# A graph network on one core: the second layer's sums wait by a loaded count for just the edge tiles they read

## Chip, cores and metric

The kernel runs on 1 core of one Trainium2 chip. The metric is device time in microseconds (us) of one execution; lower is better.

## What is computed

Two graph layers, each with a residual and a layer norm, over 6250 nodes of 128 features and 206250 edges that are sorted by destination:

```
x = layernorm(x + L0(x, w1, w2, a, src, dst))     # attention, 8 heads of 16
x = layernorm(x + L1(x, edge_weight, src, dst))
# L1:
msgs     = x[src] * edge_weight[:, None]
enhanced = segment_sum(msgs, dst)
counts   = maximum(segment_sum(edge_weight, dst), 1e-8)
enhanced = enhanced / counts[:, None]
mask     = counts > 1e-8
L1       = x * (1 - 0.3 * mask) + enhanced * (0.3 * mask)
```

The change is in L1, the second layer: for each edge the row x[src] is fetched, and the rows of all edges that end in one node are summed with their weights.

## The kernel before

**Steps, batches, groups, laps.** Edges are cut into 1612 edge tiles of 128 (`ET`), nodes into 49 node tiles of 128 (`NT`). A *step* pairs one edge tile with one node tile; since the edges are sorted, the steps walk along both, and where an edge tile reaches over the border of a node tile it has two steps. So the step of node tile n reads edge tile (step - n). There are 1664 steps (`NS`). Four steps are a batch (`B` = 4), four batches a group (`J` = 4, 16 steps, `K`), four groups a lap (`RING` = 4): 416 batches, 104 groups, 26 laps. The edge tiles come in batches of four too, 403 of them (`EB`), 25 whole laps (`E_LAPS`). The edge tiles' rows lie in a ring of 64 places (`rows`), one lap, at the tile's number modulo 64.

**The second layer's engines.**
- GpSimd gathers rows: `gather` issues 4 indirect DMAs per batch (L509), one for each edge tile, with row numbers from `idx_g`, a ring of four groups. Before batch b it waits until the sums of batch b - 4 are done (L507), which is the bound that holds for every node tile (`BEHIND` = 3).
- TensorE: `sums1` loads the 16 places of a group (`places`, L728), waits for a batch of rows (`rows_in`), for the one-hot weights `S` (`S1_ready`) and multiplies (L750). After each batch it does a part of a *share*.
- A share replaces a gather: the last batch of each odd group, number 2m + 1, is not gathered but computed as one-hot picks times the whole table `x1_parts`, 49 node tiles x 4 matmuls, spread over the eight batches of groups 2m - 1 and 2m (`share`, L769). The first `SHARED` = 48 such batches are shared.
- VectorE, `weave1`: converts row numbers three groups ahead (`next_idx1`, L1382), adds the sums of each step into the accumulators (`add1`, L1428), makes the next group's weights `S` (`flag1`, L1407) and the even picks (`pick`, L1401), and takes half of a finished share (L1418).
- ScalarE, `weave1`: copies a share's source numbers (`make_id`, L895), makes the odd picks (L913, L916) and takes the other half of the share (L902).
- SyncE: `bring_shared` brings the source numbers of each share (L419), into one of two buffers, as soon as the one before in that buffer has been copied (`id_made`). It has nothing else to do in this stretch.

Each engine runs its own program. `groups1` writes out lap 0, then loops over laps 1 to `FULL_LAPS` - 1 = 22 (four groups a turn, L281 is the loop's arithmetic and branch), then writes out the last 12 groups; GpSimd loops to lap 23.

After the last sum, `final1` on VectorE scales, mixes and takes the norms' statistics, in seven chunks; GpSimd merges the seven chunks of `x1_parts` (L521) after its last gather and then makes six of the seven products (L527); ScalarE writes the norm, SyncE brings the output out.

Of the kernel before, what the change touches and what calls it, by code (L numbers as in the profile page):

```python
# [30 lines left out]
def graph_kernel(nc, x, src, dst, edge_weight, w1, w2, a, out):  # L31
    fp32, bf16, i32, i16, u8, fp32r = mybir.dt.float32, mybir.dt.bfloat16, mybir.dt.int32, mybir.dt.int16, mybir.dt.uint8, mybir.dt.float32r
    ALU, ACT, AX = mybir.AluOpType, mybir.ActivationFunctionType, mybir.AxisListType
    ds = bass.ds

    P = 128
# [32 lines left out]
    BEHIND = -((B - 1 - RING * K + NT - 1) // B + 1)  # L69
    assert ET % B == 0 and BEHIND > 0 and ET % P and ET // P == SM - 1  # L70
    assert NG % RING == 0 and BLOCKS * XB <= RING * K
    SHARED = (E_LAPS - 1) * RING // 2
    FULL_LAPS = E_LAPS - 2
    PARTS = 2 * J
    CUTS = [NT * i // PARTS for i in range(PARTS + 1)]
    OHS = 7
# [16 lines left out]
    with ctx:  # L93
        def sb(name, shape, dt=fp32):
            return ctx.enter_context(nc.sbuf_tensor(name, shape, dt))
# [24 lines left out]
        ends_at = sb("ends_at", [P, SM])  # L120
        node_tile_row = sb("node_tile_row", [1, NS + K], u8)
        place_bytes = sb("place_bytes", [1, NS], u8)
        edge_tile_col = sb("edge_tile_col", [P, SM], i32)
        first_node = sb("first_node", [P, SM])

# [7 lines left out]
        acc_at = -(-nc.sbuf_base // ALIGN) * ALIGN  # L133
        acc = sb("acc", [P, NA, 2, WX])

        idx_g = sb("idx_g", [P, RING, K], i32)
        rows = sb("rows", [P, RING * K, WX])
        S = sb("S", [P, RING * K, P])
        logits = sb("logits", [P, RING, HEADS, K])
# [99 lines left out]
        high_made, low_made, id_made, even_pick, odd_square, odd_pick, pick_used, share_half, share_rows = sems(  # L239
            "high_made low_made id_made even_pick odd_square odd_pick pick_used share_half share_rows")  # L240
        shared_in = [sem("shared_in0"), sem("shared_in1")]

        fin_merged, fin_small, fin_w, fin_x, fin_stats, fin_var, fin_std, fin_inv, fin_rs, fin_done = (
            [sem(f"{n}{rnd}") for rnd in range(2)] for n in
# [28 lines left out]
        def early(G, n):  # L273

            return isinstance(G[0], int) and number(G) < n

        def groups(engine, one, laps=NG // RING):

            for g in range(RING):
                one((0, g))  # L280
            with engine.Fori(0, laps - 1) as it:  # L281
                base = engine.snap(it + 1)
                for step in range(RING):
                    one((base, step))

        def groups1(engine, one):

            groups(engine, one, FULL_LAPS)
            for g in range(FULL_LAPS * RING, NG):
                one((0, g))  # L290

        def is_shared(G, j):

            return G[1] % 2 == 1 and j == J - 1 and not (isinstance(G[0], int) and half(G) >= SHARED)

# [34 lines left out]
        def _(sp):  # L330
# [76 lines left out]
            sp.wait_ge(raw_zero, 1)  # L407
            sp.dma_start(src_raw[0:rest, whole, :], edge_rows[whole * P:ET, 0:P]).then_inc(raw_in, 16)

            def bring_shared(G):  # L410

                if G[1] % 2 == 0:
                    if isinstance(G[0], int) and half(G) >= SHARED:
                        return
                    buf = G[1] // 2 % 2
                    if not early(G, 4):
                        sp.wait_ge(id_made, half(G) - 1)
                    first = half(G) * (2 * J * B) + (2 * J - 1) * B
                    sp.dma_start(shared_src[:, buf, :].rearrange("p (o k e) -> p o k e", o=1, k=B),  # L419
                                 edge_rows[ds(first, B), 0:P].rearrange("(o k) e -> o k e", o=1).to_broadcast([P, B, P])) \  # L420
                        .then_inc(shared_in[buf], 16)

            for rnd, (table, done) in enumerate(((x1_rows, x1_out), (out, out_done))):
                if rnd == 1:
                    groups1(sp, bring_shared)
                for c in range(CHUNKS):
                    sp.wait_ge(fin_done[rnd], (c + 1) * CT)
                    t0, t1 = c * CT, (c + 1) * CT
                    if rnd == 1 and c == CHUNKS - 1:
                        t1 = FULL_N  # L430
                    sp.dma_start(table[t0 * P:t1 * P, :].rearrange("(t p) c -> p t c", p=P), x_sb[:, t0:t1, :]).then_inc(done, 16)
# [5 lines left out]
        def _(pool):  # L437
# [50 lines left out]
            for rnd, (table, width, arrived, ready, used) in enumerate((  # L488
                    (hi_rows, WX, rows_in, idx_ready, sums_ps), (x1_rows, C, rows_in, idx1_ready, sums1_ps))):
                if rnd == 1:  # L490
                    pool.wait_ge(U_ready, NS // B)
                    pool.memset(src_raw[:, SM - 1, :], 0).then_inc(raw_zero, 1)
                    pool.wait_ge(added, NS)
                    final0()
                    pool.wait_ge(turned_ps, 1)
                    pool.memset(acc1, 0.0).then_inc(acc1_zero, 1)
                    pool.wait_ge(x1_out, 16 * CHUNKS)

                def gather(G, batches=J):
                    pool.wait_ge(ready, number(G) + 1)  # L500
                    for j in range(batches):
                        if rnd == 1 and is_shared(G, j):
                            continue
                        if not early(G, RING):

                            pool.wait_ge(used, number(G) * (2 * J) + 2 * (j + (1 - RING * J if rnd == 0 else -BEHIND)))
                            pool.sem_inc(passed_by["pool"], 1)  # L507
                        for k in range(j * B, j * B + B):
                            pool.indirect_dma_start(rows[:, slot(G) + k, 0:width], None, table,  # L509
                                                    bass.IndirectOffsetOnAxis(ap=idx_g[:, slot(G) // K, k:k + 1], axis=0)) \  # L510
                                .then_inc(arrived[slot(G) // K][j], 16)

                if rnd == 0:
                    groups(pool, gather)
                else:
                    groups(pool, gather, E_LAPS - 1)
                    for b in range((E_LAPS - 1) * RING * J, EB, J):
                        gather((0, b // J), min(J, EB - b))
            pool.wait_ge(pick_used, SHARED * NT)
            for c in range(CHUNKS):  # L520
# [12 lines left out]
        def _(pe):  # L533
# [192 lines left out]
            def places(G):  # L726

                _, words = nc.values_load_multi_w_load_instructions(  # L728
                    place_bytes.bitcast(i32)[0:1, ds(number(G) * (K // WORD), K // WORD)], [mybir.EngineType.PE],
                    min_val=0, max_val=2 ** 30, skip_runtime_bounds_check_because="four numbers modulo RING * K, a byte each")  # L730
                place_of[:] = unpack(words, RING * K - 1, "a number modulo RING * K")


            def sums1(G):
                places(G)
                for j in range(J):
                    if is_shared(G, j):
# [39 lines left out]
                share((0, -1), j)  # L777
            pe.wait_ge(ones_set, 1)
            pe.wait_ge(place_made, 3)
            groups1(pe, sums1)  # L780


# [171 lines left out]
        def _(dve):  # L954
# [46 lines left out]
            dve.tensor_scalar(first_node[:, :], first_node[:, :], float(P), None, ALU.mult).then_inc(pre, 1)  # L1001
            dve.tensor_scalar(node_tile_row[:, 0:NS], node_tile_wide, float(NT), None, ALU.min).then_inc(node_tiles_ready, 1)
            dve.wait_ge(node_tiles_ready, 2)
            dve.tensor_copy(node_tile_wide, edge_tile_row).then_inc(place_made, 1)
            dve.memset(hj[:, NT:NA, :], 0.0).then_inc(fills, 1)
            dve.memset(src_idx[:, NS:NS + 3 * K], 0).then_inc(fills, 1)
# [372 lines left out]

            def next_idx1(G):  # L1380

                dve.tensor_copy(idx_g[:, slot(G) // K, :], src_tile[:, ds(number(G) * K, K)]).then_inc(idx1_ready, 1)  # L1382

            def next_local1(G):
                at = ds(number(G) * K, K)
# [107 lines left out]
```

## Time and profile before

| | |
|---|---|
| median of 3 runs | 4201.24 us (4192.03 to 4204.4) |
| profiled execution | 4199.2 us, span 4197.4 us |
| mean granted TensorE clock | 0.938 of full |
| first layer and its norm | to about 2279 us |
| second layer: first to last gather | 2279.3 to 4104.9 us |
| busy in the span: TensorE, VectorE, ScalarE, GpSimd | 3369.0, 3234.2, 2758.7, 3092.6 us |

A profile is one execution. Times of its rows are counted from the span's start. A share of the span mixes the two layers, which have different limits, so rows of the second layer alone are read below. Engine names in rows: PE is TensorE's matmuls, PEld its weight loads, DVE VectorE, ACT ScalarE, POOL GpSimd, SP SyncE; a q behind the name (PEldq, DVEq, SPq) is the engine's sequencer. An idle time in square brackets is the engine's own before the row, with what ended it. `hj` is the memory in which the second layer's accumulators `acc1` lie, and `ST`, `weighted` and `logits` are reused for a share's numbers.

### The profile page before, as it was taken

How to read it: one execution, taken by the hardware profiler on the slowest of the kernel's cores; microseconds unless marked ns; L12 is line 12 of the kernel's file. 1: busy time of each engine (PE TensorE's matmuls, PEld its weight loads, DVE VectorE, ACT ScalarE, POOL GpSimd, SP SyncE). 2: the span in 40 equal slices, each digit the busy share in tenths (PEclk: the TensorE clock that was granted, in tenths of full speed). 3: DMA queues.
4: the chain of work that ended last, by engine and by line, in shares of the span. 5: the costliest groups of instructions: out<-in, count | busy, mean ns of one | idle time of the engine just before them, and what ended most of it. 6: DMA issues, size and time to landing. Idle time of an engine off the chain costs nothing.

```text
span 4197.4 us, 110553 instructions
## 1 busy us (share of the span) xinstructions
PE 3369.0 (80%) x23918; PEld 3076.3 (73%) x23919; DVE 3234.2 (77%) x10223; ACT 2758.7 (66%) x5730; POOL 3092.6 (74%) x3139
## 2 busy tenths in 40 slices
PE   6877777777777777777773999999999999999953
PEld 4766666666666666666663989888898989898942
DVE  5777777777777777777778878888787878787857
ACT  4655555555555555555555988888898989898812
POOL 6777777777777777777764777777777777777773
PEclk8999999999999999999996999999999999999955
DMA  7322222222222222222221222222222222222221
GB/s 156 64 59 59 59 59 59 58 58 59 58 58 58 58 58 58 59 58 58 58 57 55 60 60 59 59 56 59 60 59 59 59 60 59 60 59 59 51 53 39
DMA packets 223821, 253.68 MB, mean 60 GB/s; under 512 B 101041, under 2 KB 172722, under 8 KB 223458
## 3 DMA queue, kind: packets, MB, share of 16 engines
q0 software_dynamic: 99520, 211.68, 21.9%
q1 hardware_dynamic: 123938, 38.78, 3.9%
q14 instruction: 333, 2.73, 0.2%
q8 instruction: 30, 0.49, 0.0%
HBM read 238.61 MB, written 14.02 MB: 60 GB/s over the span
## 4 chain that ended last, share of the span: by engine, by line
POOL 37%; PE 26%; issue 23%; DVE 7%; DMA 4%; DVEq 2%; ACT 1%; POOLq 1%; SPq 0%; ACTq 0%
POOL rows L509 37%; PE psU L769 15%; PE psP L750 7%; DMA rows<-x_rows,idx_g 2%; PE psP L680 1%; DMA rows<-hi_rows,idx_g 1%; DVE hj L1428 1%; DVE picks L1401 1%; DVE S L1407 1%; PE psU L627 1%; PE psU L631 1%; ACT x_sb L946 1%; DVEq L1428 1%; DVE acc L1183 0%; ACT picks L916 0%
## 5 line engine op out<-in xcount | busy, mean ns | idle before, releaser
L509 POOL DMA_INDIRECT rows<-hi_rows,idx_g x1664 | 1615.5, 971 | 512.3 <-issue 494.4
L509 POOL DMA_INDIRECT rows<-x_rows,idx_g x1420 | 1394.2, 982 | 446.4 <-issue 413.2
L769 PE MATMUL psU<-x_parts,picks 128*128 128x256 f32 x9408 | 1247.9, 289 | 61.2 <-DVE picks L1401 58.6
L769 PEld LDWEIGHTS psU<-x_parts,picks 128*128 128x128 f32 x9408 | 1171.5, 194 | 71.0 <-issue 58.8
L627 PE MATMUL psU<-rows,ident 128*128 128x272 f32 x1664 | 493.2, 420 | 396.5 <-DMA rows<-hi_rows,idx_g 377.3
L916 ACT ACTIVATE picks<-picks,one_col 128x512 fp32r<-128x512 f32 x1152 | 742.9, 708 | 0.0
L750 PE MATMUL psP<-rows,S 128*128 x3328 | 578.7, 312 | 182.0 <-DVE hj L1428 79.8
L1407 DVE TENSOR_SCALAR S<-psC,neg_local_g,weight_g 128x128 f32<-128x128 f32 x1680 | 677.4, 404 | 0.1
L1428 DVE TENSOR_TENSOR hj<-hj,psP 128x129 f32 x1664 | 473.2, 284 | 256.8 <-PE psP L750 205.3
L750 PEld LDWEIGHTS psP<-rows,S 128*128 128x128 f32 x3328 | 482.6, 205 | 253.3 <-issue 233.1
L627 PEld LDWEIGHTS psU<-rows,ident 128*128 128x128 f32 x1664 | 291.3, 195 | 505.7 <-DMA rows<-hi_rows,idx_g 302.8
L811 ACT ACTIVATE S<-neg_iota,neg_local_g 128x128 f32<-128x128 f32 x1680 | 531.4, 386 | 125.8 <-DVE neg_local_g L1045 117.5
L680 PE MATMUL psP<-rows,S 128*128 128x136 f32 x3328 | 516.6, 296 | 93.3 <-DVE acc L1183 88.5
L680 PEld LDWEIGHTS psP<-rows,S 128*128 128x128 f32 x3328 | 447.3, 198 | 125.6 <-DVE acc L1183 108.6
L1068 DVE SCALAR_TENSOR_TENSOR weighted<-psU,a_relu 128x512 f32<-128x512 f32 x416 | 286.2, 688 | 321.8 <-PE psU L631 314.1
L913 ACT ACTIVATE picks<-weighted,neg_node_id 128x512 fp32r<-128x512 f32 x576 | 396.8, 717 | 179.2 <-PE psU L769 173.3
L631 PEld LDWEIGHTS psU<-hj,ST 128*128 128x128 f32 x3328 | 452.8, 192 | 33.7
L1183 DVE TENSOR_TENSOR acc<-acc,psP 128x136 f32 x1664 | 436.5, 284 | 44.5 <-DVE acc L1183 17.6
L631 PE MATMUL psU<-hj,ST 128*128 x3328 | 458.3, 281 | 0.0
L913 ACT ACTIVATE picks<-logits,neg_node_id 128x512 fp32r<-128x512 f32 x576 | 385.1, 714 | 29.0 <-PE psU L769 25.8
L822 ACT ACTIVATE ST<-psT 128x512 f32<-128x512 f32 x417 | 243.3, 584 | 158.8 <-PE psT L606 98.3
L1172 DVE TENSOR_TENSOR rows<-rows 128x512 f32<-128x512 f32 x416 | 283.4, 682 | 74.8 <-issue 74.8
(173 smaller groups left out, 3317.9 us busy)
## 6 DMA issues: line engine op xcount, KB each, us to landing
rows<-hi_rows,idx_g POOLq DMA_INDIRECT x1664
rows<-x_rows,idx_g POOLq DMA_INDIRECT x1420
starts<-starts_flat SPq DMA_DIRECT2D x832, 8.0 KB
starts<-starts_flat SPq DMA_DIRECT2D x832, 0.1 KB
ST<-edge_rows SPq DMA_DIRECT2D x48, 256.0 KB
through<-through_flat SPq DMA_DIRECT2D x208, 0.5 KB
hi_rows<-rows SPq DMA_DIRECT2D x12, 272.0 KB, 3.9
x_rows<-x_sb SPq DMA_DIRECT2D x7, 448.0 KB, 3.0
```

The source lines that it names most:

```text
L509: pool.indirect_dma_start(rows[:, slot(G) + k, 0:width], None, table, bass.IndirectOffsetOnAxis(ap=idx_g[:, slot(G) // K, k:k + 1], axis=0)) \
L627: pe.matmul(U[:, 2 * i:2 * i + 2, 0:WX], ident[:, :], rows[:, s0 + 2 * i:s0 + 2 * i + 2, :], start=True, stop=True, skip_group_check=True)
L631: mm = pe.matmul(U[:, k, 0:WX], ST[:, j % 2, k * P:k * P + P], hj[:, ds(tile_of[j * B + k], 1), :], start=False, stop=True, skip_group_che ...
L680: mm = pe.matmul(psP[i][:, e * 256:e * 256 + WX], S[:, slot(Q) + k, :], rows[:, slot(Q) + k, :], start=True, stop=True)
L750: mm = pe.matmul(psP[i][:, e * 256:e * 256 + W1], S[:, slot(G) + k, :], rows[:, ds(place_of[k], 1), 0:W1], start=True, stop=True)
L769: mm = pe.matmul(U[:, e, :], picks[:, t % OHS, e * P:e * P + P], x1_parts_r[:, t, :, :].rearrange("p h c -> p (h c)"), start=(t == 0 and e ...
L811: op = act.activation(S[:, s0 + k, :], neg_iota[:, :], ACT.Square, scale=-1.0, bias=neg_local_g[:, parity(G), j * B + k:j * B + k + 1])
L913: act.activation(picks[:, t % OHS, :], shared_id[buf % 2], ACT.Square, bias=neg_node_id[:, t:t + 1]).then_inc(odd_square, 1)
L916: act.activation(picks[:, t % OHS, :], picks[:, t % OHS, :].bitcast(fp32), ACT.Relu, scale=-1.0, bias=one_col[:, :]) \
L1183: dve.tensor_tensor(at, at, psP[k // 2 % 2][:, k % 2 * 256:k % 2 * 256 + width], ALU.add).then_inc(done, 1)
L1407: op = dve.tensor_scalar(S[:, slot(G) + k, :], psC[:, 0:P], neg_local_g[:, parity(G), k:k + 1], weight_g[:, parity(G), k:k + 1], ALU.is_eq ...
L1428: dve.tensor_tensor(at, at, psP[k // 2 % 2][:, k % 2 * 256:k % 2 * 256 + W1], ALU.add).then_inc(added1, 1)
```

## The change

- `sums1` no longer waits for the rows of its own batch. A byte per batch is loaded, `LEAD` less a quarter of the node tile of the batch's last step (`leads`; `LEAD` = 13), and TensorE waits until `rows_upto` has reached the batch's number + 1 + that byte. So it waits for just the edge tiles that it reads.
- SyncE keeps that count: `report_rows` waits for each batch of edge tiles in order, gathered or shared, and adds one. `rows_upto` starts at 13. SyncE brings a share's numbers from the same loop, two shares ahead.
- TensorE gets an added semaphore increment (`passed_by["pe"]`) after each of these waits, and a second load for each group.
- VectorE makes the bytes in the setup (two small operations).
- `idx_g` holds two laps. To address it, VectorE's and GpSimd's loops get a body of two laps (`double_groups`, `double_groups1`).
- `SHARED` goes from 48 to 50, `FULL_LAPS` from 23 to 24.

```diff
-    SHARED = (E_LAPS - 1) * RING // 2
-    FULL_LAPS = E_LAPS - 2
+    SHARED = E_LAPS * RING // 2
+    FULL_LAPS = E_LAPS - 1
+    LEAD = NT // B + 1
+    assert FULL_LAPS % 2 == 0
...
+        lead_bytes = sb("lead_bytes", [1, NS // B], u8)
...
-        idx_g = sb("idx_g", [P, RING, K], i32)
+        idx_g = sb("idx_g", [P, 2 * RING, K], i32)
...
+        def double_groups(engine, one, laps):
+
+            for g in range(2 * RING):
+                one((0, g))
+            with engine.Fori(0, laps // 2 - 1) as it:
+                base = engine.snap(it * 2 + 2)
+                for step in range(2 * RING):
+                    one((base, step))
+
+        def double_groups1(engine, one):
+
+            double_groups(engine, one, FULL_LAPS)
+            for g in range(FULL_LAPS * RING, NG):
+                one((0, g))
...
-            def bring_shared(G):
-
-                if G[1] % 2 == 0:
-                    if isinstance(G[0], int) and half(G) >= SHARED:
-                        return
-                    buf = G[1] // 2 % 2
-                    if not early(G, 4):
-                        sp.wait_ge(id_made, half(G) - 1)
-                    first = half(G) * (2 * J * B) + (2 * J - 1) * B
...
+            def bring_shared(target, buf):
+
+                first = target * (2 * J * B) + (2 * J - 1) * B
...
+            def report_rows(G):
+
+                if G[1] % 2 == 0 and not (isinstance(G[0], int) and half(G) + 2 >= SHARED):
+                    sp.wait_ge(id_made, half(G) + 1)
+                    bring_shared(half(G) + 2, G[1] // 2 % 2)
+                for j in range(J):
+                    if isinstance(G[0], int) and number(G) * J + j >= EB:
+                        continue
+                    if is_shared(G, j):
+                        sp.wait_ge(share_rows, half(G) + 1)
+                    else:
+                        sp.wait_ge(rows_in[slot(G) // K][j], (lap(G) + (NG // RING + 1)) * (16 * B))
+                    sp.sem_inc(rows_upto, 1)
...
-                    groups1(sp, bring_shared)
+                    bring_shared(0, 0)
+                    bring_shared(1, 1)
+                    sp.sem_inc(rows_upto, LEAD)
+                    groups1(sp, report_rows)
...
-                    groups(pool, gather, E_LAPS - 1)
-                    for b in range((E_LAPS - 1) * RING * J, EB, J):
+                    double_groups(pool, gather, FULL_LAPS)
+                    for b in range(FULL_LAPS * RING * J, EB, J):
...
+            def leads(G):
+
+                _, words = nc.values_load_multi_w_load_instructions(
+                    lead_bytes.bitcast(i32)[0:1, ds(number(G), 1)], [mybir.EngineType.PE],
+                    min_val=0, max_val=2 ** 30, skip_runtime_bounds_check_because="LEAD less four leads of at most LEAD, a byte each")
+                return unpack(words, LEAD, "a step's edge tile is behind it by at most its node tile")
+
             def sums1(G):
                 places(G)
+                rest = leads(G)
                 for j in range(J):
-                    if is_shared(G, j):
-                        pe.wait_ge(share_rows, half(G) + 1)
-                    elif not (isinstance(G[0], int) and number(G) * J + j >= EB):
-
-                        without = SHARED // 2 if G[1] % 2 == 1 and j == J - 1 else 0
-                        pe.wait_ge(rows_in[slot(G) // K][j], (lap(G) + (NG // RING + 1 - without)) * (16 * B))
+                    pe.wait_ge(rows_upto, number(G) * J + (j + 1) + rest[j])
+                    pe.sem_inc(passed_by["pe"], 1)
                     pe.wait_ge(S1_ready, number(G) * J + (j + 1))
...
+            leads = node_tile_wide.rearrange("o (b k) -> o b k", k=B)[:, :, B - 1]
+            dve.tensor_scalar(leads, leads, B.bit_length() - 1, None, ALU.logical_shift_right).then_inc(leads_made, 1)
+            dve.wait_ge(leads_made, 1)
+            dve.tensor_scalar(lead_bytes[:, :], leads, -1.0, float(LEAD), ALU.mult, ALU.add).then_inc(leads_made, 1)
...
-            groups1(dve, weave1)
+            double_groups1(dve, weave1)
```

## Rows read from the trace of the kernel before

**Rows 1.** The page: the span, and the shares' matmuls (busy us, mean ns | idle before).
```profile
span 4197.4 us, 110553 instructions
...
L769 PE MATMUL psU<-x_parts,picks 128*128 128x256 f32 x9408 | 1247.9, 289 | 61.2 <-DVE picks L1401 58.6
```
**Rows 2.** Busy time by stretch: length, then us (instructions) of PE, PEld, DVE, ACT, POOL; clock.
```profile
3850.00:4000.00 150.00, 139.37 (x1093) 133.53 (x1092) 124.32 (x402) 132.21 (x209) 114.72 (x116) 0.98 0.21 53
...
4050.00:4105.00 55.00, 22.48 (x87) 19.58 (x88) 26.42 (x97) 0.00 (x0) 41.59 (x45) 0.50 0.21 53
```
**Rows 3.** Two lines (ns, first and last start): the sums; the gathers, idle before.
```profile
L750 PE MATMUL psP<-rows,S x3328: 271/275/579, 2299.6 to 4152.3; 128*128 x196
...
L509 POOL DMA_INDIRECT rows<-x_rows,idx_g x1420: 940/945/2337, 2279.3 to 4104.9; - x178
...
  PE psP L750: 18.0, 59
```
**Rows 4.** The gathers' line by stretch: 22 laps of the loop; the end without shares.
```profile
2372.50:3958.00 1585.50, 1210.23 (x1232) 0.96 0.23 59
4055.00:4105.00 50.00, 37.81 (x41) 0.50 0.21 53
```
**Rows 5.** TensorE's waits from 2300 to 3990: us, times, longest.
```profile
PE psP L750 <- DMA rows<-x_rows,idx_g: 20.3, 23, 1.4
```
**Rows 6.** The loops' branches (L281) from 3010 to 3024, TensorE's and VectorE's sequencer.
```profile
L281 PEldq COMPARE_BRANCH  x1: 215/215/215, 3010.1 to 3010.1; - x1
...
L281 DVEq COMPARE_BRANCH  x1: 63/63/63, 3011.4 to 3011.4; - x1
L281 DVEq FUSED_REGOPS  x1: 98/98/98, 3016.1 to 3016.1; - x1
```
**Rows 7.** TensorE's matmuls in order of time around and after that jump.
```profile
3011.41 1.55 PE L750 MATMUL psP<-rows,S 128*128 x8
...
3021.45 5.42 PE L769 MATMUL psU<-x_parts,picks 128*128 128x256 f32 x24
3026.71 1.06 PE L750 MATMUL psP<-rows,S 128*128 x8
...
3083.09 1.56 PE L750 MATMUL psP<-rows,S 128*128 x8
```
**Rows 8.** The last gather, the merges, the sums of its batch, and a stall.
```profile
4104.92 0.94 POOL L509 DMA_INDIRECT rows<-x_rows,idx_g  x1 [0.30 <-issue]
...
4105.88 14.46 POOL L521 TENSOR_TENSOR x_sb<-x_parts 128x896 f32<-128x896 f32 x7
...
4108.20 2.08 PE L750 MATMUL psP<-rows,S 128*128 x8 [2.77 <-DMA rows<-x_rows,idx_g]
...
4114.72 5.66 DVE L1382 CAST idx_g<-src_idx 128x16 int32<-128x16 int16 x1
```
**Rows 9.** The last sums, the first scaling, the second chunk's mixing.
```profile
4147.47 3.89 PE L750 MATMUL psP<-rows,S 128*128 x12 [0.20 <-issue]
...
4154.14 0.19 DVE L1279 TENSOR_SCALAR rows<-hj 128x49 f32<-128x49 f32 x1
...
4161.68 1.89 DVE L1316 SCALAR_TENSOR_TENSOR x_sb<-x_sb,rows 128x128 f32<-128x128 f32 x7
```
**Rows 10.** TensorE's sequencer: a load, register operations, a semaphore increment (ns: min/median/max).
```profile
L728 PEldq TENSOR_LOAD <-place_bytes x4: 328/332/334, 2526.2 to 2577.7; - x4
...
L750 PEldq ALU_OP  x112: 36/36/36, 2517.7 to 2587.4; - x112
...
L624 PEldq EVENT_SEMAPHORE  x314: 51/51/51, 99.9 to 2184.9; - x157
```
**Rows 11.** The first share's numbers: brought, and copied.
```profile
2276.17 23.23 SPq L419 DMA_DIRECT2D ST<-edge_rows  x4
...
2281.19 0.63 ACT L895 ACTIVATE weighted<-ST 128x512 f32<-128x512 int32 x1 [4.46 <-DMA ST<-edge_rows]
```
**Rows 12.** VectorE in the setup.
```profile
46.64 0.23 DVE L1021 CAST weighted<-S 128x128 f32<-128x128 int32 x1 [2.19 <-DMA S<-edge_rows,edge_tile_col]
```

More of the change, by code:

```diff
@@ L241, in graph_kernel @@
         shared_in = [sem("shared_in0"), sem("shared_in1")]
+        leads_made, rows_upto = sems("leads_made rows_upto")
         fin_merged, fin_small, fin_w, fin_x, fin_stats, fin_var, fin_std, fin_inv, fin_rs, fin_done = (
@@ L408, in _ @@
             sp.dma_start(src_raw[0:rest, whole, :], edge_rows[whole * P:ET, 0:P]).then_inc(raw_in, 16)
-            def bring_shared(G):
-                if G[1] % 2 == 0:
-                    if isinstance(G[0], int) and half(G) >= SHARED:
-                        return
-                    buf = G[1] // 2 % 2
-                    if not early(G, 4):
-                        sp.wait_ge(id_made, half(G) - 1)
-                    first = half(G) * (2 * J * B) + (2 * J - 1) * B
-                    sp.dma_start(shared_src[:, buf, :].rearrange("p (o k e) -> p o k e", o=1, k=B),
-                                 edge_rows[ds(first, B), 0:P].rearrange("(o k) e -> o k e", o=1).to_broadcast([P, B, P])) \
-                        .then_inc(shared_in[buf], 16)
+            def bring_shared(target, buf):
+                first = target * (2 * J * B) + (2 * J - 1) * B
+                sp.dma_start(shared_src[:, buf, :].rearrange("p (o k e) -> p o k e", o=1, k=B),
+                             edge_rows[ds(first, B), 0:P].rearrange("(o k) e -> o k e", o=1).to_broadcast([P, B, P])) \
+                    .then_inc(shared_in[buf], 16)
+            def report_rows(G):
[10 more added lines that the diff above has]
+                    sp.sem_inc(rows_upto, 1)
             for rnd, (table, done) in enumerate(((x1_rows, x1_out), (out, out_done))):
                 if rnd == 1:
-                    groups1(sp, bring_shared)
+                    bring_shared(0, 0)
+                    bring_shared(1, 1)
+                    sp.sem_inc(rows_upto, LEAD)
+                    groups1(sp, report_rows)
                 for c in range(CHUNKS):
@@ L509, in gather @@
                             pool.indirect_dma_start(rows[:, slot(G) + k, 0:width], None, table,
-                                                    bass.IndirectOffsetOnAxis(ap=idx_g[:, slot(G) // K, k:k + 1], axis=0)) \
+                                                    bass.IndirectOffsetOnAxis(ap=idx_g[:, slot(G) // K if rnd == 0 else G[1] % (2 * RING), k:k + 1], axis=0)) \
                                 .then_inc(arrived[slot(G) // K][j], 16)
@@ L779, in _ @@
             pe.wait_ge(place_made, 3)
+            pe.wait_ge(leads_made, 2)
             groups1(pe, sums1)
@@ L1003, in _ @@
             dve.wait_ge(node_tiles_ready, 2)
+            leads = node_tile_wide.rearrange("o (b k) -> o b k", k=B)[:, :, B - 1]
+            dve.tensor_scalar(leads, leads, B.bit_length() - 1, None, ALU.logical_shift_right).then_inc(leads_made, 1)
+            dve.wait_ge(leads_made, 1)
+            dve.tensor_scalar(lead_bytes[:, :], leads, -1.0, float(LEAD), ALU.mult, ALU.add).then_inc(leads_made, 1)
+            dve.wait_ge(leads_made, 2)
             dve.tensor_copy(node_tile_wide, edge_tile_row).then_inc(place_made, 1)
@@ L1380, in next_idx1 @@
             def next_idx1(G):
-                dve.tensor_copy(idx_g[:, slot(G) // K, :], src_tile[:, ds(number(G) * K, K)]).then_inc(idx1_ready, 1)
+                dve.tensor_copy(idx_g[:, G[1] % (2 * RING), :], src_tile[:, ds(number(G) * K, K)]).then_inc(idx1_ready, 1)
             def next_local1(G):
```

## The prediction, made before the change was run

> **What bounds the kernel now.** First the page: the span of 4197.4 us covers both layers [rows 1], so the second layer has to be read alone. Second, busy time by stretch: up to 4000 TensorE is busy 139.37 us of 150, 93%, at a granted clock of 0.98, and from 4050 it is busy 22.48 of 55 at half the clock [rows 2]. That looks like TensorE as the bound. Third, the gather line itself: 1420 gathers, each lasts 0.94 or a little more, and GpSimd is idle some 0.30 us between two [rows 3, 8]. The 59 gaps that are put down to a matmul sum to 18.0 us, which is 0.30 each, the gap that any two gathers have. So GpSimd never waits for TensorE in this layer. It does 56 gathers a lap (four groups, 14 of 16 batches), and 22 laps take 1585.5 us: 72.07 a lap, 1.287 a gather [rows 4]. With no shares beside it a gather takes 1.25 [rows 4].
>
> TensorE follows. Its sums wait for DMA rows 23 times up to 3990, 20.3 us in all, or 0.9 a lap [rows 5]; its own lap, if rows were always there, is then at most 72.07 - 0.9 = 71.2. Where does that go? Once a lap VectorE's loop jumps back: branch at 3011.4, next instruction at 3016.1 [rows 6]. The 14 batches from 3026.71 to 3083.09 take 56.4, 4.03 each [rows 7]. Around the jump two batches take 15.3 (3011.41 to 3026.71), and the shares at 3021.45 run at half speed, 5.42 us for 24 matmuls, after the idle time [rows 7]. So a lap costs 64.4 without the jump and 15.3 - 8.1 = 7.2 more with it, 71.6: both engines run at one pace, GpSimd by itself and TensorE by VectorE's jump.
>
> Then the end. Shares stop with group 94, near 4000 [rows 2]. From there TensorE waits some three us for each batch of rows, 2.77 for the last [rows 8]. The last gather starts at 4104.92, its batch (402) is summed at 4108.20 [rows 8], and only then can 13 more batches of steps follow, though all their rows have long been in. They end with the last add before 4154.14 [rows 9]: 49.2 us after the last gather, 5.7 of it one VectorE stall [rows 8]. The mixing and norms after that take 43.3 to the span's end of 4197.4 [rows 1, 9].
>
> **The wait that goes away.** A step of node tile n reads edge tile (step - n). Before, batch b of steps waits for batch b of rows; after, for batch b - n/4, up to 12 batches less. The last batches have n = 48 or more: 413 needs 402 batches, 414 and 415 need the last one. So if TensorE has caught up, two batches are left instead of 14. From the sums of batch 414 (start 4147.47) to the scaling is 6.7 us [rows 9]; with the 3.3 us from last gather to its sums [rows 8] and about 0.2 for the way over SyncE, the scaling starts 10.2 after the last gather, not 49.2. **Gain 39.0.** It is worth nothing in the laps themselves, since GpSimd does not wait there.
>
> **Two more shares.** SHARED goes from 48 to 50, each 4 gathers: 8 x 1.25 = **10.0 off GpSimd**. Against this, GpSimd's gathers are slower beside the shares (1.287 to 1.25 [rows 4]); shares now reach to group 98, about 44 gathers more: +1.6. Each share is 196 matmuls of TensorE, 1247.9 / 48 = 26 us [rows 1]: 52 more. They lie in groups 94 to 98, where TensorE idled about half the time [rows 2].
>
> **Has TensorE the time to catch up?** VectorE's loop body is doubled, so it jumps 11 times, not 22: 7.2 / 2 = 3.6 a lap off. Added per group: a load (0.33) and its unpacking, per batch a sum, a wait and a semaphore increment [rows 10]. At worst all of it shows: 4 x (0.33 + 8 x 0.036) + 16 x (2 x 0.036 + 0.051) = 4.4 a lap. At best nothing: TensorE's queue takes the jump at 3010.1, and the first sums behind it start at 3011.41 with no gap noted [rows 6, 7], so it works 1.3 us ahead. I take 1.2 (0.3 a group start, where the two loads meet), nearest to the rows that show the sequencer ahead. Its lap becomes 64.4 + 3.6 + 1.2 = **69.2**, between 68.0 and 72.4. At 69.2 it gains 2.9 a lap on GpSimd, 0.6 of a batch, as fast as n/4 grows (12 batches in 26 laps).
>
> **SyncE is past two new things.** It now brings a share's source rows only when all rows before group 2m have landed, for share m + 2. A bring takes from 2276.2 to 2281.2, 5 us [rows 11]; the copy and the first picks after it some 3. ScalarE stops at make_id in group 2m + 2 until then, behind it its odd picks, and behind those TensorE's shares. Group 2m + 2 is 8 batches behind group 2m, and 8 us are 1.6 batches of GpSimd's: so TensorE can be 6 to 7 batches ahead while shares last, not 12. This cap costs nothing on GpSimd's path. Is 6 to 7 enough? TensorE leaves the shares (batch 396) when about 389 have landed, near 4039; 20 batches at 2.65 to 2.75 (VectorE's four adds and four flags [rows 9]) and one 5.7 stall take it to 4100. Last gather: 4104.9 - 10.0 + 1.6 = 4096.5, whose rows are there at 4100. Just in time.
>
> **Small terms.** VectorE's two new one-partition operations in the setup, under 1 us, fall into its 2.19 us wait for the first tables [rows 12]: nothing. If that cover went, 1 us. At the end GpSimd's seven merges take 14.46 and end 15.4 after the last gather [rows 8]; its first product (I allow 2 us for it) then ends at +17 to +18, and VectorE wants it 7.5 after the scaling starts (4161.68), at 10.2 + 7.5 = 17.7 [rows 9]. I add 1.5, between 0 and 4. The doubled ring of row numbers and GpSimd's doubled body change no instruction count; and in a lap of 72.07 with 56 gathers at 1.25 to 1.29 there is no room for a stall at its own jump [rows 4].
>
> **Sum.** 4197.4 - 39.0 - 10.0 + 1.6 + 1.5 = 4151.5 of span, and 1.8 around it: 4153.3 against the profiled 4199.2 (the times of before). The median of the runs is 2.0 above that execution: **4155**.
>
> The VectorE jump is what the argument rests on. The Trainium skill ("Runtime: NRT & Kernel Launch", Instruction fetch mechanics) says that an engine holds two 16 KiB pages of instructions, TensorE eight, and that a jump out of them waits for a fetch. By that rule the trace agrees: VectorE's jump costs 4.7 us and TensorE's 0.2, though TensorE's body is far longer [rows 6]. The same rule speaks against the change in one place, the slow rival below: a TensorE body over 2048 instructions would stall too.
>
> **Rivals.**
> *TensorE does not get ahead* (its added waits take back what the jump gives, lap 71 to 72). For it: the pace was level before, 71.2 to 72.07. Against: the sequencer's 1.3 us. Then, with its first sums at 2299.6 [rows 3] and 99 groups or 24.75 laps to the last share, it leaves the shares at 2299.6 + 24.75 x 71.8 = 4077, with 20 batches and a stall to go, 61 us: scaling at 4138 rather than 4106.7, result 4155 + 31 = 4186; at lap 71.0, 4167.
> *The cap is tighter* (3 to 4 batches, if bring and picks take three batches' time): 3 batches late of 5 us, less 6 us of slack: 4164.
> *Slower:* TensorE's lap passes 72.5. Its end is 2299.6 + 24.75 P + 61 + 43.3, which is 4197.4 at P = 72.5; above that each us of lap costs 25. The one mechanism that reaches it is a stall at TensorE's own jump, as VectorE has now: 4.7 to 7.2 a lap, P = 73.9 to 76.4, 1.4 to 3.9 above 72.5, result 4236 to 4298. For it: some 90 loads, register and semaphore operations join a body that already has 1040 matmuls and weight loads. Against it: some 1400 instructions became some 1500, and the jump now takes 0.215 us.
> *It gives only the gathers*, 10 us: 4192, if the new wait still ended last, that is if the lead were none and the shares of groups 94 to 98 filled what the tail gave back; close to "same".
> *More than forecast*: the merges cost nothing, the way over SyncE neither, and the gathers beside the two new shares run at 1.25: 1.5 + 0.2 + 1.6 less, 4152; and were the whole stretch of sums to begin 8 us earlier through gathers that fewer VectorE stalls make faster, which nothing in the rows shows, 4144.
>
> **How the numbers follow.** A difference under 0.3%, 12.6 us, can't be told from none. TensorE ahead, with or without the tighter cap (4144 to 4170): 0.68. No lead (4170 to 4188): 0.14. Only the gathers: 0.08, half of it within 0.3%. Slower: 0.09. Faster than 4144: 0.01 to 0.02. Faster thus 0.86, same 0.05, slower 0.09. The range 4143 to 4186 leaves out under 0.2; the likeliest case alone is 4147 to 4166.
>
> **What would show it.** Right: the last gather near 4096; some 10 us later, not 49, the first scaling; VectorE's jumps 11, each 4 us; between groups 94 and 98 shares still run at TensorE's full clock; sums start before their own batch's rows have landed; GpSimd's lap still 72.1. Wrong: TensorE's waits for rows unchanged after 4040, ScalarE waiting for the share's source in each second group for more than 5 us, a gap over 0.30 before a gather in the laps (then TensorE holds GpSimd up), or a gap after TensorE's branch. What would make the prediction wrong most easily is TensorE's lap, 69.2, where 2.6 us decide between 46 us and 15.

## The result, and the profile after

The changed kernel takes 4147.02 us in the median of 4 runs (4141.05 to 4148.24), beside 4198.65 us in 4 runs of the kernel before (4192.03 to 4204.4). The ratio is 0.9872, 95% interval 0.9857 to 0.9887; a later series (e8) gives 0.9872 again, 0.9856 to 0.9889. That is 1.28%, 52 to 53 us less. The forecast was 4155.

The profiled execution took 4141.05 us. The page of the kernel after: the span, the gathers and the sums (busy us, mean ns | idle before).
```profile
span 4139.2 us, 113547 instructions
...
L539 POOL DMA_INDIRECT rows<-x_rows,idx_g x1412 | 1377.9, 976 | 444.0 <-issue 412.0
...
L784 PE MATMUL psP<-rows,S 128*128 x3328 | 560.8, 304 | 114.5 <-SPq L448 46.5
```
L539, L784, L803, L1319, L1422 and L551 of the kernel after are L509, L750, L769, L1279, L1382 and L521 before. L448 is SyncE's `rows_upto` increment: TensorE's sums now wait for that instead of for a transfer.

Two lines of the kernel after (ns min/median/max, first and last start): gathers and sums, against [rows 3].
```profile
L539 POOL DMA_INDIRECT rows<-x_rows,idx_g x1412: 940/946/2342, 2273.7 to 4080.7; - x177
...
L784 PE MATMUL psP<-rows,S x3328: 271/275/579, 2293.4 to 4088.9; 128*128 x196
```
Before, the last sums started 47.4 us after the last gather; now 8.2.

The end in the timeline of the kernel after (start, duration, engine, line), against [rows 8, 9].
```profile
4080.67 0.95 POOL L539 DMA_INDIRECT rows<-x_rows,idx_g  x1 [0.30 <-issue]
4081.64 14.41 POOL L551 TENSOR_TENSOR x_sb<-x_parts 128x896 f32<-128x896 f32 x7
4084.23 2.09 PE L784 MATMUL psP<-rows,S 128*128 x8 [3.49 <-SPq L448]
4090.75 5.36 DVE L1319 TENSOR_SCALAR rows<-hj 128x49 f32<-128x49 f32 x1
4096.03 0.19 DVE L1320 TENSOR_SCALAR rows<-hj 128x49 f32<-128x49 f32 x1
...
4097.14 2.58 POOL L557 TENSOR_TENSOR rows<-hj,rows 128x896 f32<-128x896 f32 x1 [1.09 <-DVE rows L1326]
```
One wait of 3.49 us, then the sums of the last two batches, and the scaling starts 10.1 us after the last gather's start. But the scaling, 0.19 us before [rows 9], lasts 5.36, and it ends within 0.1 us of GpSimd's seven merges (4081.64 + 14.41 = 4096.05).

**Where the 58.2 us of the two spans are.** A span is the start of the first gather, plus the length of the gathers, plus the way from the last gather to the scaling, plus the rest:

| us | before | after | difference |
|---|---|---|---|
| first gather starts | 2279.3 | 2273.7 | -5.60 |
| first to last gather (count) | 1825.62 (1420) | 1806.97 (1412) | -18.65 |
| last gather to scaling | 49.22 | 10.08 | -39.14 |
| scaling to the end | 43.26 | 48.45 | +5.19 |

### The profile page after: what moved, and what is told of

Its sections match the earlier page's. It is cut to its first block, busy times and chain, and to the rows that moved or that the text cites. A ratio compares the mean times of both kernels' runs of the same rounds, so it can differ in the third digit from the quotient of the medians.

```text
span 4139.2 us, 113547 instructions
## 1 busy us (share of the span) xinstructions
PE 3363.0 (81%) x24310; PEld 3077.0 (74%) x24311; DVE 3264.5 (79%) x10277; ACT 2826.9 (68%) x5830; POOL 3077.1 (74%) x3131
## 4 chain that ended last, share of the span: by engine, by line
POOL 50%; issue 22%; PE 18%; DVE 5%; DMA 2%; ACT 1%; DVEq 1%; POOLq 1%; SPq 0%; ACTq 0%
POOL rows L539 50%; PE psU L803 10%; PE psP L784 5%; DMA rows<-x_rows,idx_g 1%; PE psP L710 1%; DMA rows<-hi_rows,idx_g 1%; DVE hj L1468 1%; ACT x_sb L981 1%; DVE S L1447 1%; PE psU L657 0%; POOLq L536 0%; DVE picks L1441 0%; PE psU L661 0%; DVE x_sb L1356 0%; DVEq L1468 0%
## 5 line engine op out<-in xcount | busy, mean ns | idle before, releaser
L539 POOL DMA_INDIRECT rows<-hi_rows,idx_g x1664 | 1615.5, 971 | 507.6 <-issue 496.6
L539 POOL DMA_INDIRECT rows<-x_rows,idx_g x1412 | 1377.9, 976 | 444.0 <-issue 412.0
L803 PE MATMUL psU<-x_parts,picks 128*128 128x256 f32 x9800 | 1265.4, 285 | 71.9 <-DVE picks L1441 57.8
L803 PEld LDWEIGHTS psU<-x_parts,picks 128*128 128x128 f32 x9800 | 1190.6, 190 | 76.7 <-issue 58.3
L951 ACT ACTIVATE picks<-picks,one_col 128x512 fp32r<-128x512 f32 x1200 | 773.9, 708 | 0.0
L784 PE MATMUL psP<-rows,S 128*128 x3328 | 560.8, 304 | 114.5 <-SPq L448 46.5
L784 PEld LDWEIGHTS psP<-rows,S 128*128 128x128 f32 x3328 | 468.1, 195 | 185.3 <-issue 161.3
L710 PEld LDWEIGHTS psP<-rows,S 128*128 128x128 f32 x3328 | 445.6, 198 | 126.5 <-DVE acc L1223 109.7
L948 ACT ACTIVATE picks<-weighted,neg_node_id 128x512 fp32r<-128x512 f32 x600 | 411.3, 717 | 94.9 <-PE psU L803 91.1
L948 ACT ACTIVATE picks<-logits,neg_node_id 128x512 fp32r<-128x512 f32 x600 | 407.1, 716 | 45.4 <-PE psU L803 43.3
```

Source lines behind the costliest of these rows:

```text
L710: mm = pe.matmul(psP[i][:, e * 256:e * 256 + WX], S[:, slot(Q) + k, :], rows[:, slot(Q) + k, :], start=True, stop=True)
L803: mm = pe.matmul(U[:, e, :], picks[:, t % OHS, e * P:e * P + P], x1_parts_r[:, t, :, :].rearrange("p h c -> p (h c)"), start=(t == 0 and e ...
L948: act.activation(picks[:, t % OHS, :], shared_id[buf % 2], ACT.Square, bias=neg_node_id[:, t:t + 1]).then_inc(odd_square, 1)
L951: act.activation(picks[:, t % OHS, :], picks[:, t % OHS, :].bitcast(fp32), ACT.Relu, scale=-1.0, bias=one_col[:, :]) \
```

## The experiments

Ratios are to the kernel before, run on the same chip in the same series; the changed kernel stands at 0.9872 in both of its series.

**e1, the wait for the own batch put back**, by SyncE's count, all else as changed:
```diff
-   pe.wait_ge(rows_upto, number(G) * J + (j + 1) + rest[j])
+   pe.wait_ge(rows_upto, min(number(G) * J + (j + 1), EB) + LEAD)   # inside the loop without the min
```


> The changed kernel, but TensorE waits for the rows of its own batch again (the count plus the full 13, never beyond the last batch); everything else of the change stays. Theory A (the wait gives the end of the stretch, GpSimd sets the laps): after the last gather 92 us again instead of 58.5, so 34 us more than the changed kernel, about 4181, up to 4190 if the gathers fall back to 1.287 us. Theory B (the gain is in the laps, from the doubled loop): stays near 4150.

4170.51 us, ratio 0.9948 (0.9931 to 0.9964). It is 0.76% or 32 us slower than the changed kernel; last gather to scaling is 48.8 us again. So the tail goes with the wait. With the two shares taken back instead (e2) it stays at 10.2 us, with VectorE's doubled body taken back (e4) at 10.1. The 34 us expected of it came out as 32, and the 4181 as 4170.51, since all of e1's gathers together take 3.7 us less than the changed kernel's, and the kernel before ran at 4193.95 on e1's chip, not at 4198.65.

**e2, 48 shares**, all else as changed:
```diff
-    SHARED = E_LAPS * RING // 2
+    SHARED = (E_LAPS - 1) * RING // 2      # and the laps that go with it
```


> The changed kernel with 48 shared batches instead of 50. Theory A: 8 gathers more at 1.25 to 1.28 us, 10 us more than the changed kernel, 4157, and the way from the last gather to the end unchanged at 58.5. Rival: the two shares cost TensorE what they save GpSimd, so no difference, 4147.

4149.0 us, ratio 0.9895 (0.9878 to 0.9911): the two shares are worth 0.23%, 9.6 us. The interval meets that of the changed kernel, so the size rests on e10 as well.

**e3, only the doubled loop and ring**, in the kernel before:
```diff
-        idx_g = sb("idx_g", [P, RING, K], i32)
+        idx_g = sb("idx_g", [P, 2 * RING, K], i32)
...
-            groups1(dve, weave1)
+            double_groups1(dve, weave1)
```


> The kernel before with only the doubled loop bodies of VectorE and GpSimd (and the ring of two laps); waits and 48 shares as before. Theory A: GpSimd sets the pace and does not wait, so no difference, 4199 within 4. Rival (VectorE's jump sets the pace of the laps): 3.6 us a lap off, some 40 us of 11 jumps and more, 4160 or less.

4188.19 us, ratio 0.9985 (0.9976 to 0.9995): some 6 us, between 2 and 10, under the 12.6 us that the prediction set as the least difference. The rival's 40 us are out. GpSimd sets the pace, and halving VectorE's jumps hardly touches it.

**e4, VectorE's loop body of one lap** in the changed kernel, the doubled ring addressed by a register:
```diff
-   dve.tensor_copy(idx_g[:, G[1] % (2 * RING), :], ...)
+   dve.tensor_copy(idx_g[:, ds(number(G) & (2 * RING - 1), 1), :], ...)
...
-            double_groups1(dve, weave1)
+            groups1(dve, weave1)
```


> The changed kernel, but VectorE's loop has a body of one lap again (the place in the ring comes from a register), so 23 jumps and not 11. Theory A: TensorE's lap grows by 3.6 us to about 72, it gets no lead, leaves the shares near 4077 and the scaling starts some 30 us later: 4175 to 4190. Rival (the jump is hidden, the lead is there anyway): 4147.

4144.63 us, ratio 0.9885 (0.9869 to 0.9902), 5.5 us above the changed kernel by the ratios, which their intervals do not tell from nothing. Last gather to scaling is 10.1 us all the same. That is the miss: the doubled loop body was to be what TensorE's lead depends on. The count of what was done by 3958 us shows the lead. Sums (8 matmuls a batch) and gathers (4 a batch) up to there, of the kernel before:
```profile
2290.00:3958.00 1668.00, 486.63 (x2968) 407.40 (x2968) 0.97 0.23 59
...
2270.00:3958.00 1688.00, 1281.97 (x1303) 0.96 0.23 60
```
the kernel after:
```profile
2290.00:3958.00 1668.00, 502.75 (x3064) 419.70 (x3064) 0.99 0.23 59
...
2270.00:3958.00 1688.00, 1284.07 (x1314) 0.99 0.23 60
```
and e4:
```profile
2290.00:3958.00 1668.00, 511.11 (x3056) 422.31 (x3056) 1.00 0.22 59
...
2270.00:3958.00 1688.00, 1286.83 (x1311) 0.99 0.23 60
```
Before: 2968 / 8 = 371 batches summed, and 1303 / 4 + 46 shares = 371.8 gathered or shared: no lead. After: 383 against 374.5, a lead of 8.5 batches. With VectorE's loop body of one lap: 382 against 373.8, a lead of 8.2.

Why does it not matter? Two waits tell, from 2300 to 3990 (us, times, longest): VectorE's at its jump, before the row-number cast that opens a loop body, and TensorE's for VectorE's adds. The times of the first are the jumps taken: 21 in the kernel before, 10 in the kernel after, 22 in e4, 10 in e1 (the loop's last turn does not jump; the texts ahead count it too). The kernel before:
```profile
DVE idx_g L1382 <- issue: 74.7, 21, 4.3
PE psP L750 <- DVE hj L1428: 70.1, 44, 3.1
```
the kernel after, e4, and e1:
```profile
PE psP L784 <- DVE hj L1468: 25.6, 32, 1.8
DVE idx_g L1422 <- issue: 20.5, 10, 2.2
```
```profile
DVE idx_g L1422 <- issue: 47.3, 22, 2.4
PE psP L784 <- DVE hj L1468: 26.9, 38, 1.3
```
```profile
PE psP L784 <- DVE hj L1468: 31.2, 31, 2.2
...
DVE idx_g L1422 <- issue: 19.8, 10, 2.3
```
That is 3.6 us idle a jump before, and 2.0 to 2.2 in the other three. It is not the lead that shortens it, since e1 has none. The jump itself is shorter, and what starts beside it differs. Here are the transfer of a share's numbers (SyncE) and VectorE's branch and next instruction, in e1; in the kernel before, the branch is at 3011.4 and the next instruction at 3016.1 [rows 6]:
```profile
2990.00 0.38 SPq L432 DMA_DIRECT2D ST<-edge_rows  x1
```
```profile
L294 DVEq COMPARE_BRANCH  x1: 63/63/63, 2997.3 to 2997.3; - x1
L294 DVEq FUSED_REGOPS  x1: 98/98/98, 3000.1 to 3000.1; - x1
```
and the transfer in the kernel before:
```profile
3010.63 0.37 SPq L419 DMA_DIRECT2D ST<-edge_rows  x1
```
In the kernel before, e3 and e10 a transfer of 256 KB is issued 0.2 to 0.8 us before each of the 52 jumps, and from the branch to VectorE's next instruction it is 3.5 to 5.1 us (mean 4.2 in the kernel before and in e10, 3.7 in e3). In the kernel after, e1 and e4 SyncE issues it elsewhere in the lap, never in the 2 us before a jump, and all 42 jumps take 2.8 to 3.2 us (mean 2.9 to 3.0). So SyncE's new order most likely shortened the jump, by taking the transfer away from just before it. (In e4 one transfer is issued 0.5 us after a branch, and that jump takes 2.9 us.) No run moved the transfer and nothing else.

**e5, the lead held to 6 batches** (the loaded byte is `LEAD` less at most 6):
```diff
+            dve.tensor_scalar(leads, leads, 6.0, None, ALU.min).then_inc(leads_made, 1)
```


> The changed kernel, but the lead of the sums over the rows is cut to at most 6 batches instead of 12. Theory A: after the last rows 8 batches are left instead of 2, 6 x 2.65 us = 16 more than the changed kernel, 4163. Rival (some 6 batches of lead are all that is used, as while the shares last): 4147.

4169.32 us, ratio 0.9925 (0.9908 to 0.9941), 22 us slower than the changed kernel. Last gather to scaling is 37.5 us. The timeline of e5 after the last gather shows the 6 us that it takes beyond the 16 expected:
```profile
4088.05 14.25 POOL L552 TENSOR_TENSOR x_sb<-x_parts 128x896 f32<-128x896 f32 x7
...
4088.90 13.44 DVE L1425 CAST idx_g<-src_idx 128x16 int32<-128x16 int16 x1
4102.26 0.16 DVE L1429 CAST neg_local_g<-neg_local 128x16 f32<-128x16 bf16 x1
...
4103.93 2.45 PE L785 MATMUL psP<-rows,S 128*128 x8 [11.16 <-DVE hj L1471]
```
A cast of 128 x 16 numbers, issued just after the merges, lasts 13.44 us and ends with them; TensorE waits 11.16 us behind it. The same cast took 5.66 us in the kernel before [rows 8], where it was issued 5.6 us before the merges' end at 4120.34.

**e6, VectorE's even picks cut to 2 of 512 columns** (this leaves out most of the even node tiles' picks from the shares):
```diff
+   wide = B * P if early(G, 0) else 2
-   dve.tensor_scalar(picks[:, t % OHS, :], shared_id[buf % 2], ...)
+   dve.tensor_scalar(picks[:, t % OHS, 0:wide], shared_id[buf % 2][:, 0:wide], ...)
```


> The changed kernel with VectorE's even picks cut to 2 of 512 columns after the first share: this leaves out most of the making of the even one-hot picks, so the shares' values are not the reference's; all waits and counts stay. Theory P (the slow gathers, those over 1.02 us, come from the picks, as GpSimd and VectorE get in each other's way): every gather 0.945, pace 1.25 instead of 1.28, last gather some 40 us earlier, 4105 to 4110. Rival (they come from the DMA traffic): slow gathers as before, 4147.

4102.9 us, ratio 0.9768 (0.9752 to 0.9785). The gathers' groups from 2300 to 4110, first of e6 and then of the kernel after:
```profile
L539 POOL DMA_INDIRECT rows<-x_rows,idx_g x1395 | 1316.7, 944 | 425.1 <-issue 401.4 <-PE psP L784 21.3 <-DVE idx_g L1422 2.4
```
```profile
L539 POOL DMA_INDIRECT rows<-x_rows,idx_g x1393 | 1357.7, 975 | 424.5 <-issue 406.5 <-PE psP L784 18.0
```
The mean falls from 975 to 944 ns and the idle time stays 0.30 a gather: a gather that is clearly longer than 0.94 us is so because of VectorE's wide picks beside it. The traces of all kernels say the same: the gathers that overlap no even pick take 0.944 us in the mean, and each one over 1.02 us overlaps one (208 in the kernel before, 194 after, 4 in e6), but for the seven of e7 below. The gathers' length falls from 1807.0 to 1763.8.

**e7, the seven merges on VectorE**, one in each of batches 400 to 406, GpSimd's removed:
```diff
-                pool.tensor_tensor(x_sb[:, chunk(c), :], x1_parts[:, chunk(c), 0, :], x1_parts[:, chunk(c), 1, :], ALU.add)
+                dve.tensor_tensor(x_sb[:, chunk(c), :], x1_parts[:, chunk(c), 0, :], x1_parts[:, chunk(c), 1, :], ALU.add)
```


> The changed kernel with the seven merges of the two halves of x1 moved from GpSimd, after its last gather, to VectorE, one each in the batches 400 to 406. Theory P (VectorE's first scaling takes 5.36 us since GpSimd's merges hold it up until they end): it takes 0.2, 5.3 us less, 4142, less at most 1 for slower gathers beside the merges. Rival (the 5.36 us is an instruction fetch or belongs to the code at that place): the stall stays, 4147 or a little more.

4146.09 us, ratio 0.9866 (0.985 to 0.9883), no difference from the changed kernel that can be told. The scaling took 0.19 us, so the merges were indeed its wait. The timeline of e7 around two of the merges shows where the gain went:
```profile
4050.17 1.08 DVE L1481 TENSOR_TENSOR x_sb<-x_parts 128x896 f32<-128x896 f32 x1
4050.28 1.79 POOL L540 DMA_INDIRECT rows<-x_rows,idx_g  x1 [0.30 <-issue]
4052.37 0.94 POOL L540 DMA_INDIRECT rows<-x_rows,idx_g  x1 [0.30 <-issue]
4053.62 0.94 POOL L540 DMA_INDIRECT rows<-x_rows,idx_g  x1 [0.30 <-issue]
4054.60 1.09 DVE L1481 TENSOR_TENSOR x_sb<-x_parts 128x896 f32<-128x896 f32 x1
4054.87 1.64 POOL L540 DMA_INDIRECT rows<-x_rows,idx_g  x1 [0.30 <-issue]
```
A gather beside each of the seven merges takes 1.6 to 1.8 us instead of 0.94. That makes some 5 us, on the path.

**e8, the changed kernel once more**, five rounds:

> The changed kernel as it is, once more, to see how much of the profile's 58 us belongs to it. If the earlier start of the first gather (2273.7 against 2279.3 us) belongs to the change, it is there again; if it is chance, the start lies anywhere between 2271 and 2282 and the span moves with it. The gathers' pace is expected again at 1.280 to 1.282 us (before 1.2865), the tail from the last gather to the scaling at 10 us and the scaling at 5.4 us. Time 4144 to 4150 us, ratio 0.987 to 0.989.

4136.5 us (4135.09 to 4137.76), ratio 0.9872 (0.9856 to 0.9889). Its first gather starts at 2270.5, its gathers take 1804.2 us, the scaling 5.33.

**e9, the merges on TensorE**: two identity products a node tile into the shares' memory in batches 400 to 406, ScalarE copies the sums out:
```diff
+   mm = pe.matmul(U[:, i * C:i * C + C], ident[:, :], x1_parts[:, c * CT + i, half_of, :],
+                  start=half_of == 0, stop=half_of == 1)
...
+   act.activation(x_sb[:, chunk(c), :], psU[c % 2]..., ACT.Copy).then_inc(fin_merged[1], 1)
...
-   pool.tensor_tensor(x_sb[:, chunk(c), :], x1_parts[:, chunk(c), 0, :], x1_parts[:, chunk(c), 1, :], ALU.add)
```


> The changed kernel with GpSimd's merges of the first halves of the seven edge-sum tiles' inputs given to TensorE (identity products in batches 400 to 406, ScalarE copies them out). Theory: VectorE's 5.4 us scaling waits only for GpSimd's seven merges, so without them the scaling takes 0.2 us, and as nothing of VectorE's is added the last gathers keep their 0.94 us: 5 us under the changed kernel, about 4142 us. Rival: TensorE's lead at the end (12 batches) is eaten by the extra products, the last sums come later than the last gather by as much, and the time is that of the changed kernel or above it, 4147 to 4155 us.

4130.81 us (4127.03 to 4131.13), ratio 0.9855 (0.9838 to 0.9871); on the same chip as e8, all four runs below all four of e8, the medians 5.7 us apart. The end of e9 in the timeline:
```profile
4075.84 0.95 POOL L540 DMA_INDIRECT rows<-x_rows,idx_g  x1 [0.30 <-issue]
...
4079.40 2.13 PE L781 MATMUL psP<-rows,S 128*128 x8 [3.50 <-SPq L449]
...
4085.97 0.19 DVE L1336 TENSOR_SCALAR rows<-hj 128x49 f32<-128x49 f32 x1
```
Still 10.1 us from the last gather to the scaling, the scaling back at 0.19, and the last gathers at 0.94. The 98 products fit into TensorE's idle time, so the rival fell. This version is faster than the kernel before by 1.45% and than the changed one, beside which it ran, by 0.14%.

**e10, the kernel before with 50 shares** and nothing else:
```diff
-    SHARED = (E_LAPS - 1) * RING // 2
-    FULL_LAPS = E_LAPS - 2
+    SHARED = E_LAPS * RING // 2
+    FULL_LAPS = E_LAPS - 1
```


> The kernel before with 50 shared batches instead of 48 and nothing else of the change. The number of gathers falls from 1420 to 1412. Theory: only the gathers count, 8 fewer at 1.2 to 1.29 us give 9.6 to 10.3 us, ratio 0.9976; tail from the last gather to the scaling stays at 49 us. Rival: the sums of the two more shared batches wait in this kernel for later bring transfers, and part of the 10 us is lost in GpSimd's idle time: ratio 0.999 to 1.000.

4181.45 us, ratio 0.998 (0.9971 to 0.999): 8.3 us. Last gather to scaling stays at 48.7 us. The first gather starts at 2268.9, so the early start that the profile after showed is not the change's: it lies at 2268.7 to 2270.5 in the profiles of this chip, 2271.6 to 2275.0 in those of e1 to e4 on another, and 2277.0 to 2281.3 in e5 to e7 on a third. The kernel before ran at 4189.72, 4193.95 and 4200.12 us on them, in the same order.

## Why the prediction was right, and where it was wrong

**The wait, 39.0: right.** The measured tail is shorter by 39.1 us in the profiles (49.2 to 10.1), and e1 puts 32 us on the wait in the runs. e1 shares the doubled loop and faster gathers with the changed kernel, and has the scaling at 0.19 us, since there the merges are over by then: 48.8 - 10.1 - 5.2 = 33.5 is what its profile leads one to expect.

**Two shares, 10.0: right.** 9.6 us by e2 and 8.3 by e10, each within 2 us of the forecast. That TensorE's 52 us for them lie in its idle time is right too: no gather of the kernel after but the first has more than 0.31 us of idle time before it, and TensorE took the two shares' matmuls at 0.28 us each, at a granted clock of 1.00 from 3990 to 4015.

**Gathers slower beside the two shares, +1.6: wrong in sign.** The pace went from 1.2865 us a gather (1825.6 / 1419) to 1.2807, and to 1.2787 in e8: 8.7 us less in the profiles beside the 10 for the count. e6 shows what the pace hangs on: VectorE's even picks. The pace in the profiles, the gathers' busy time beyond 0.945 us each, summed over all of them, and how many last over 1.02 us:

| kernel | pace | excess us | over 1.02 us |
|---|---|---|---|
| before | 1.2865 | 52.3 | 208 |
| e10, two shares | 1.2877 | 53.4 | 218 |
| e4, changed but one-lap body | 1.2851 | 49.8 | 203 |
| e3, doubled body alone | 1.2846 | 49.4 | 229 |
| e1, changed but own batch awaited | 1.2780 | 39.8 | 152 |
| changed, and e8 | 1.2807, 1.2787 | 43.6, 40.8 | 194, 173 |
| e6, picks cut | 1.2500 | 0.4 | 4 |

Only the doubled body and SyncE's count together bring the excess to 40 to 44 (e2, e5 and e9 lie there too, and e7 but for its seven merges); a lead is not needed for it (e1). That VectorE then issues its picks at other moments against the gathers is the likely reason. It was not shown: no run moved the picks and nothing else.

**TensorE's lap, and "the VectorE jump is what the argument rests on": wrong.** The lap that came out is (3893.1 - 2431.2) / 21 = 69.6 us between the first sums of batches 32 and 368, near the 69.2 of the forecast, but not for its reason. In e4, with 22 jumps, it is 70.1, where the forecast's way gives 71.6 + 1.2 = 72.8. The step that failed is "a lap costs 64.4 without the jump and 7.2 more with it". First, the 7.2 are of one lap, whose jump took 4.7 us; over the 21 jumps before, the two batches after a jump take 14.0 us in the mean, 5.9 more than two of 4.03. They hold no wait for rows: from 3000 to 3090, TensorE's sums wait 6.0 us for VectorE's adds and nothing for rows. Second, and above all, this is no fixed price of a jump. The two batches stay at 13.8 us in e3 and take 12.5 in e1, 11.7 in the kernel after and 10.1 in e4: 5.7, 4.4, 3.6 and 2.0 more. So 22 jumps of e4 cost TensorE some 44 us, the 10 of the kernel after some 36, and the 21 before some 124. From e3 to e1 the price falls without any lead, with the shorter jump of e4's section; why it falls further with a lead, and most in e4, stays open. That TensorE's lap came out near the forecast although this step was wrong is luck.

In the kernel after TensorE still waits for SyncE's count all along (TensorE's waits from 2300 to 3990: us, times, longest), against [rows 5]:
```profile
PE psP L784 <- SPq L448: 28.4, 34, 1.5
```
Its lap is set by the rows that it may use, and that number grows by 12 batches in 26 laps through n / 4: 71.7 - 12 / 26 x 71.7 / 16 = 69.6. It has capacity left with either loop body (in e4 these waits are 24.5 us in 32). For the same reason the rival "TensorE does not get ahead" had no ground: its price, 31 us, was right for a kernel without a lead (e1), its condition was not.

**The cap through the bring, 6 to 7 batches: there, but softer.** The mechanism is there (the copy of a share's numbers, kernel after: what it waited for):
```profile
L930 ACT ACTIVATE weighted<-ST x25: 614/617/633, 2275.3 to 3931.0; 128x512 f32<-128x512 int32 x25
...
  DMA ST<-edge_rows: 23.9, 10
```
One of the ten is for the first share; the other nine, 19.8 us in all and 4.7 at most, start at 3645 us, when the lead is about 7 batches by the order of sums and gathers in the timeline. They do not stop it: the lead is 8 at batch 384, 9 at 396 and 11 at 408. e5 prices a real cap: at 6 batches 22 us.

**The merges, +1.5, between 0 and 4: mis-sized, +5.2, and the mechanism was another.** The text had the first product late behind the merges. What is late is VectorE's scaling, before any product. The row for it stood in the prediction as "one VectorE stall" of 5.7 us [rows 8], taken as one of VectorE's own. It ends at 4114.72 + 5.66 = 4120.38; the merges end at 4105.88 + 14.46 = 4120.34. e5 (13.44 us), e7 and e9 (0.19) show that the merges cause it. VectorE's adds and flags, which take an input from the memory that the matmuls write, kept 0.29 and 0.40 us beside the same merges. The Trainium skill ("SBUF — State Buffer", Who interferes with whom) says that GpSimd and VectorE share one pair of ports, that a VectorE copy, cast or scalar operation can take it when it meets some conditions, and that who comes second is blocked for the whole instruction. The trace agrees, and goes further: the cast waited for the rest of seven instructions, 13.44 us, not for the one of 2 us that ran.

**Small terms.** The setup operations cost nothing that shows: e9, with them, starts its gathers at 2268.7, e10, without, at 2268.9. The way over SyncE is as taken: the scaling starts at +10.1 to +10.2, forecast 10.2. No branch of TensorE stalls, each takes 0.2 us: the slow rival did not come. GpSimd's lap, forecast unchanged at 72.1, is 56 x 1.2807 = 71.7.

**The sum.** Forecast -39.0 - 10.0 + 1.6 + 1.5 = -45.9. Measured in the profiles -39.1 - 10.0 - 8.7 + 5.2 - 5.6 = -58.2, of which the last 5.6, the earlier start, is not the change's. Without it -52.6; the medians say 51.6 and 53.2. Of the 6.7 us between -52.6 and the forecast, 10.3 are the gathers' pace, with 3.7 of the merges against it. The pace and the earlier start are also why the last gather starts at 4080.7 and not near the 4096 of the forecast.

## What to carry to other kernels

A wait for "everything up to me" where less is read costs nothing while the producer sets the pace and everything in the tail: price it from the last transfer onward, and check with the old wait in the new kernel. A stall read in a trace belongs to whoever ends at the same moment on another engine: look there before it is called the engine's own. And the price of a stall, read in one kernel, need not hold in the next, even for the same instruction: list what starts just before it, here a transfer of 256 KB, and ask whether the change moves that. One lap is also too few to read it from: 7.2 us in the lap read, 5.9 in the mean of 21, and 2.0 to 4.4 in the kernels with the new count.

## What the runs showed of the hardware

- GpSimd's seven adds in a row held a VectorE cast of 16 columns for 5.66 and 13.44 us and a scalar operation for 5.2 to 5.4, each to the end of the last of the seven; VectorE operations with an input from the memory that the matmuls write ran on at 0.29 and 0.40 us.
- In the other direction, GpSimd's gathers (0.94 us) took up to some 1.2 us beside VectorE's 512-column picks of 0.48 us, and 1.6 to 1.8 beside a 1.08 us add with two inputs of 896 columns. Without the wide picks 1412 gathers took 43 us less.
- VectorE's jump back in its loop took 3.5 to 5.1 us in all 52 cases where a 256 KB transfer had been issued 0.2 to 0.8 us before it, and 2.8 to 3.2 us in all 42 where none had been in the 2 us before.
- The same work before the first gather took 2268.7 to 2281.3 us, within 2 to 4 us on one chip and up to 13 between three.
